# Second input buffers, masks built in two parts, other issue orders and 14 products without use in an attention + expert kernel

## The chip, the cores and the metric

The kernel runs on one core of one Trainium2 chip. The metric is the device time of one execution in microseconds; a profiled execution also has a span, from its first to its last instruction.

## The reference, cut to what matters

Eight batches of 128 tokens by 512 features, all fp32. Each batch goes through a chain of products:

```python
c   = x @ cond_weight[id].T                  # one of 8 weights of 512x512, chosen by batch
q, k, v = c @ Wq, c @ Wk, c @ Wv             # 32 query heads, 8 key/value groups, head size 16
q, k = rope(q), rope(k)
ctx = softmax(causal(q k^T) / 4) @ v
x1  = x + ctx @ Wo
y   = x1 @ W2.T + 0.5 * (x1 @ lora_A[id2]) @ lora_B.T
out = x1 + y @ W_base.T + b_base + 2 * (two of 8 rank-16 experts of y, softmax gated)
```

## The kernel before, in words

A program of five hand-ordered instruction streams: `sp` (SyncE, all DMAs), `pool` (GpSimd), `act` (ScalarE), `dve` (VectorE) and `pe` (TensorE). Each stream is a written-out list of steps such as `split_c(3)`. A step waits on semaphores for its inputs and then runs; an engine executes its list strictly in that order. Nothing else sets the order of the work.

**Precision.** Each fp32 operand is split into `hi` (a rounded copy in fp32r, made by ScalarE) and `lo` (value minus `hi`, made by VectorE or GpSimd). TensorE then does three products for one: hi*hi, hi*lo, lo*hi.

**Setup.** `warm_up(16)` multiplies the identity 16 times on TensorE and waits for `tables_made` >= 1, the identity that GpSimd builds in `tables()`. `fuse(0)` to `fuse(9)` multiply the second condition's weight into the expert weights once; each writes one of two banks, and `fuse(n)` waits until `fuse(n-2)` or `fuse(n-1)` was split out by `split_fused` on ScalarE and VectorE. `owns()` on VectorE builds small selection tables from the identity, with bf16 copies of the mask factors (`here`, `ident_b`, `after`); its count of 12 lets the first `mask` go.

**Per batch f.** `load_condition(f)` brings the batch's 1 MB weight (`cond_raw`) and 256 KB turned input (`xt_raw`). ScalarE (`split_xt`, `split_condition`) makes the hi parts, GpSimd the lo parts. TensorE: `condition(f)` (12 products of 512 columns), `transpose_c`, `project_q/kv_high/low`, `transpose_qk`, `scores_late` (the later half of the queries) and `scores_early`. The softmax needs maxima: VectorE `maxima_*`, `double_*`, TensorE `turn_maxima`, VectorE `spread_maxima`, TensorE `less_maxima`, then ScalarE `exp_late`/`exp_early`. Then `context`, `project_out`, `transpose_x1`, `ffn_high/low`, `ffn_rank`, `project_low`, `choose_experts`, `gate_hidden`, `transpose_hidden`, `finish`. The TensorE list weaves the front part of batch f with the rear part of batch f-2.

**The buffers.** There is one `cond_raw` and one `xt_raw`. The load of batch g waits until GpSimd has made every lo part of batch g-1 (`cond_lo`, `xt_lo`):

```python
                if g == 1:
                    sp.wait_ge(cond_lo_first, KT)
                else:
                    sp.wait_ge(cond_lo, KT * (g - 1))
                sp.wait_ge(xt_lo, g)
```

`keep_busy(n)` is defined in the tensor block before and not called there.

Of the kernel before, what the change touches and what calls it, by code (L numbers as in the profile page):

```python
# [5 lines left out]
ALU = mybir.AluOpType  # L6
# [13 lines left out]
def build_program(nc, x, x_t, cond_ids, lora_ids, cond_w_t, w_qkv, w_o, cos, sin, w2, lora_a, lora_b, ffn_t, base_bias,  # L20
# [37 lines left out]
    with ExitStack() as ctx:  # L58
# [25 lines left out]
        cond_raw = sb("cond_raw", [P, KT, D])  # L84
# [33 lines left out]


# [17 lines left out]
        xt_raw = sb("xt_raw", [P, KT, P])  # L137
# [45 lines left out]
        cond_in, xt_in, x_in, a_in = sem("cond_in"), sem("xt_in"), sem("x_in"), sem("a_in")  # L183
# [78 lines left out]
        def _(sp):  # L262
            def load_condition(g):
                n = sp.value_load(ids[0:1, g:g + 1], min_val=0, max_val=NCOND - 1)
                if g == 1:
                    sp.wait_ge(cond_lo_first, KT)
                else:
                    sp.wait_ge(cond_lo, KT * (g - 1))
                sp.wait_ge(xt_lo, g)
                sp.dma_start(cond_raw[:, :, :],  # L270
                             cond_w_t[bass.ds(n, 1), :, :].rearrange("a (k p) o -> p (a k) o", p=P)
                             ).then_inc(cond_in, 16)
                sp.dma_start(xt_raw[:, :, :], x_t[g:g + 1, :, :].rearrange("a (k p) s -> p (a k) s", p=P)
                             ).then_inc(xt_in, 16)
# [20 lines left out]
            def first_loads():  # L295
# [3 lines left out]
                for k in range(KT):  # L299
                    sp.dma_start(stage_ffn[:, k, :], ffn_t[k * P:(k + 1) * P, :]).then_inc(ffn_in[k], 16)  # L300
                sp.dma_start(xt_raw[:, :, :], x_t[0:1, :, :].rearrange("a (k p) s -> p (a k) s", p=P)
                             ).then_inc(xt_in, 16)
                sp.wait_ge(ids_in, 32)
                n = sp.value_load(ids[0:1, 0:1], min_val=0, max_val=NCOND - 1)
                for k in range(KT):
                    sp.dma_start(cond_raw[:, k:k + 1, :], cond_w_t[bass.ds(n, 1), k * P:(k + 1) * P, :]
                                 .rearrange("a p o -> p a o")).then_inc(cond_first_in[k], 16)
# [25 lines left out]
            load_a(2)  # L333
            load_condition(5)
            load_a(3)
            store(0)
            load_x(3)
            load_condition(6)
            store(1)
            load_x(4)  # L340
            load_a(4)
            load_condition(7)
            store(2)
            store(3)
            load_a(5)
            load_x(5)
            load_a(6)
# [10 lines left out]
        def _(pool):  # L358
# [22 lines left out]
            def split_xt(g):  # L381
                pool.wait_ge(xt_hi, g + 1)
                pool.tensor_tensor(xt.lo[:, :, :], xt_raw[:, :, :], f32(xt.hi[:, :, :]), ALU.subtract  # L383
                                   ).then_inc(xt_lo, 1)

            def split_condition(g, k):
                pool.wait_ge(cond_hi, KT * g + k + 1)
                pool.tensor_tensor(cond_w.lo[:, k, :], cond_raw[:, k, :], f32(cond_w.hi[:, k, :]), ALU.subtract  # L388
# [49 lines left out]
            split_condition(1, 1)  # L438
            split_condition(1, 2)
            split_condition(1, 3)  # L440
            split_condition(2, 0)
            split_condition(2, 1)
            add_rotated(1, rope_q, 0, D)
            add_rotated(1, rope_k, D, KV)
            split_xt(2)
            split_condition(2, 2)
            split_condition(2, 3)
            split_output(0)
            split_output(1)
            split_output(2)  # L450
            split_output(3)
            split_condition(3, 0)
            split_experts()
            split_condition(3, 1)
            split_xt(3)
            add_rotated(2, rope_q, 0, D)
            split_a(0)
            add_rotated(2, rope_k, D, KV)
            split_condition(3, 2)
            split_condition(3, 3)  # L460
            add_bias(0)
            split_condition(4, 0)
            split_condition(4, 1)
            split_xt(4)
            add_rotated(3, rope_q, 0, D)
            add_x_base(0)
            add_rotated(3, rope_k, D, KV)
            split_condition(4, 2)
            split_a(1)
            split_condition(4, 3)  # L470
            split_a(2)
            split_condition(5, 0)
            add_out(0)
            split_condition(5, 1)
            add_bias(1)
            add_rotated(4, rope_q, 0, D)
            add_rotated(4, rope_k, D, KV)
            add_x_base(1)
            split_condition(5, 2)
            split_xt(5)  # L480
            split_condition(5, 3)
            add_out(1)
            split_xt(6)
            split_condition(6, 0)
            add_bias(2)
# [4 lines left out]
            split_a(3)  # L490
            add_x_base(2)
            split_condition(6, 3)
            add_out(2)
            split_condition(7, 0)
            add_bias(3)
            add_x_base(3)
            split_condition(7, 1)
            add_out(3)
            add_rotated(6, rope_k, D, KV)
            split_a(4)  # L500
            add_rotated(6, rope_q, 0, D)
            split_condition(7, 2)
            split_xt(7)
            split_condition(7, 3)
            add_bias(4)
            split_a(5)
            add_rotated(7, rope_q, 0, D)
            add_rotated(7, rope_k, D, KV)
            add_x_base(4)
            add_out(4)  # L510
            split_a(6)
            add_bias(5)
            split_a(7)
            add_bias(6)
# [3 lines left out]
        def _(act):  # L518
# [3 lines left out]
            def split_xt(g):  # L522
                act.wait_ge(xt_in, 16 * (g + 1))
                if g > 0:
                    act.wait_ge(c_done, g)
                copy(flat(xt.hi), flat(xt_raw)).then_inc(xt_hi, 1)

            def split_condition(g, ks):
                for k in ks:
                    if g == 0:  # L530
                        act.wait_ge(cond_first_in[k], 16)
                    else:
                        act.wait_ge(cond_in, 16 * g)
                        act.wait_ge(c_done, g)
                    copy(cond_w.hi[:, k, :], cond_raw[:, k, :]).then_inc(cond_hi, 1)
# [133 lines left out]
            split_qkv(2)  # L669
            split_fused(2)  # L670
            split_qkv(3)
            split_c(0)
            split_fused(3)
            split_condition(1, range(0, 1))
            split_fused(4)
            split_xt(1)
            split_condition(1, range(1, 3))
            copy_v(0)
            split_fused(5)
            split_q(0)  # L680
            split_k(0)
            split_condition(1, range(3, 4))
            split_fused(6)
            copy_c(1)
            split_c(1)
            split_condition(2, range(0, 1))
            split_fused(7)
            split_condition(2, range(1, 2))
            copy_v(1)
            split_condition(2, range(2, 4))  # L690
            split_xt(2)
# [5 lines left out]
            split_output(0)  # L697
            split_output(1)
            exp_early(0)
            split_experts()  # L700
            split_fused(9)
            split_a(0)
            copy_c(2)
            split_output(2)
            split_c(2)
            split_output(3)
            split_condition(3, range(0, 2))
            split_context(0)
            split_xt(3)
            copy_v(2)  # L710
            exp_late(1, range(2))
            split_condition(3, range(2, 3))
            exp_late(1, range(2, PAIRS))
            split_x1(0)
            split_q(2)
            split_k(2)
            split_condition(3, range(3, 4))
            empty_left(0)
            exp_top(0)
            exp_early(1)  # L720
            split_hidden(0)
            copy_c(3)
            split_c(3)
            split_xt(4)
            empty_right(0)
            split_condition(4, range(0, 2))
            split_context(1)
            split_a(1)
# [3 lines left out]
            split_condition(4, range(2, 3))  # L732
            split_x1(1)
            split_k(3)
            split_condition(4, range(3, 4))
            split_q(3)
            split_a(2)
# [4 lines left out]
            split_condition(5, range(0, 1))  # L742
            copy_c(4)
            split_condition(5, range(1, 2))
            split_c(4)
            split_context(2)
            empty_right(1)
# [3 lines left out]
            split_condition(5, range(2, 3))  # L751
            split_xt(5)
# [1170 lines left out]
```

## Time and profile before

| | |
|---|---|
| median of 3 runs | 230.97 us |
| lowest, highest | 229.81, 232.29 us |
| the profiled execution | 230.24 us, its span 228.5 us |
| mean granted TensorE clock | 0.983 of full |
| busy: TensorE, VectorE, ScalarE, GpSimd | 208.4, 170.5, 111.6, 93.8 us |

A busy time is the sum over the span in which the engine had an instruction running. The 1.74 us between time and span lie outside the first and the last instruction. Section 4 of the profile gives a chain: the work that ended last, followed back through what released it.

### The profile page before, as it was taken

Reading aid. Unit: us, or ns where it says so; the run is one execution under the profiler, and the core shown is the slowest. Engines: PE = TensorE matmul, PEld = TensorE weight load, DVE = VectorE, ACT = ScalarE, POOL = GpSimd, SP = SyncE. Lnnn points to the kernel's source line nnn. Section 1 sums busy time; section 2 is a strip of 40 time slices with the busy share of each in tenths; the row PEclk is TensorE's granted clock in tenths of the full one; section 3 lists DMA queues with packets and bytes.
Section 4 is the critical chain, followed back from the end, with each engine's and each line's share of the span. In section 5 each row is a group of like instructions: output and inputs, shape, how many; then the busy total and the mean of one; then the engine's idle time right before and its main releaser. Section 6 shows DMA issues by size and latency. Waiting matters only on the chain.

```text
span 228.5 us, 4740 instructions
## 1 busy us (share of the span) xinstructions
PE 208.4 (91%) x1687; PEld 163.2 (71%) x1687; DVE 170.5 (75%) x476; ACT 111.6 (49%) x255; POOL 93.8 (41%) x106
## 2 busy tenths in 40 slices
PE   6899949999899999999999599999999989699994
PEld 6778948786578777768787387867877766367784
DVE  1799492964988697968786587598769799867863
ACT  4697542667483457542743375529552641403210
POOL 6200670476986039408480639275820342001120
PEclk9999999999999999999999999999999999769999
DMA  5999707005102700361027002611200030003011
GB/s 134 345 402 353 265 0 232 3 0 180 52 0 59 230 2 6 80 222 46 1 57 262 8 1 57 214 65 46 60 11 3 1 92 14 1 0 95 0 47 46
DMA packets 18411, 21.11 MB, mean 92 GB/s; under 512 B 5844, under 2 KB 9940, under 8 KB 18388
## 3 DMA queue, kind: packets, MB, share of 16 engines
q1 hardware_dynamic: 18388, 20.81, 28.7%
q8 instruction: 13, 0.21, 0.4%
q14 instruction: 10, 0.08, 0.1%
HBM read 18.71 MB, written 2.10 MB: 91 GB/s over the span
## 4 chain that ended last, share of the span: by engine, by line
PE 63%; DVE 14%; ACT 7%; DMA 6%; issue 4%; SPq 3%; POOL 2%; DVEq 0%; POOLq 0%; ACTq 0%
PE bank L1347 12%; PE bank L1348 10%; PE bank L1352 9%; DMA xt_raw<-x_t 4%; PE bank L1442 3%; PE bank L1458 3%; DVE max_both L902 3%; PE bank L1372 3%; PE bank L1383 3%; PE bank L1358 3%; PE bank L1418 3%; DMA stage_b<-w 3%; ACT late L520 3%; PE bank L1460 2%; PE bank L1459 2%
## 5 line engine op out<-in xcount | busy, mean ns | idle before, releaser
L388 POOL TENSOR_TENSOR cond_w_lo<-cond_raw,cond_w_hi 128x512 fp32r<-128x512 f32 x28 | 35.9, 1290 | 44.5 <-ACT cond_w_hi L520 44.4
L407 POOL TENSOR_TENSOR rope_b<-rope_a,rope_b 128x512 f32<-128x512 f32 (+1 forms) x16 | 15.0, 946 | 30.6 <-DVE rope_b L997 30.6
L1347 PE MATMUL bank<-qkv_w_hi,c_t_hi 128*128 128x512 f32 (+1 forms) x64 | 21.3, 349 | 3.1 <-DVE c_t_lo L831 3.1
L902 DVE TRANSPOSE_TENSOR_REDUCE max_both<-bank 128x16 f32<-128x512 f32 x32 | 20.1, 684 | 5.1 <-PE bank L1392 5.1
L1347 PE MATMUL bank<-fused_w_hi,late 128*128 128x324 f32 (+2 forms) x68 | 21.1, 324 | 2.0 <-ACT late L520 2.0
L520 ACT ACTIVATE cond_w_hi<-cond_raw 128x512 fp32r<-128x512 f32 x32 | 19.6, 628 | 3.6 <-DMA cond_raw<-cond_w_t 2.4
L641 ACT ACTIVATE stage_a<-bank 128x512 f32<-128x512 f32 x32 | 16.6, 602 | 8.0 <-PE bank L1418 7.9
L1348 PE MATMUL bank<-qkv_w_lo,c_t_hi 128*128 128x512 f32 (+1 forms) x64 | 20.5, 336 | 0.0
L1348 PE MATMUL bank<-fused_w_lo,late 128*128 128x324 f32 (+2 forms) x68 | 19.9, 306 | 0.0
L1458 PE MATMUL bank<-cond_w_hi,xt_hi 128*128 128x512 f32 x32 | 13.5, 422 | 3.3 <-DVE q_t_lo L1029 2.5
L383 POOL TENSOR_TENSOR xt_lo<-xt_raw,xt_hi 128x512 fp32r<-128x512 f32 x8 | 10.3, 1288 | 15.0 <-ACT xt_hi L520 15.0
L520 ACT ACTIVATE late<-bank 128x512 fp32r<-128x512 f32 (+1 forms) x16 | 7.0, 437 | 19.2 <-PE bank L1583 11.6
L1347 PEld LDWEIGHTS bank<-qkv_w_hi,c_t_hi 128*128 128x128 f32 x64 | 12.0, 188 | 6.0 <-DVE c_t_lo L831 4.3
L1347 PEld LDWEIGHTS bank<-fused_w_hi,late 128*128 128x128 f32 x68 | 12.8, 188 | 4.2 <-issue 3.5
L520 ACT ACTIVATE stage_b<-bank 128x324 f32<-128x324 f32 (+1 forms) x10 | 5.2, 519 | 19.5 <-PE bank L1573 9.9
L1347 PE MATMUL bank<-shared,late 128*128 128x512 f32 x32 | 14.3, 446 | 0.0
L402 POOL TENSOR_TENSOR late<-a_raw,late 128x128 fp32r<-128x128 f32 x8 | 3.7, 462 | 24.7 <-ACT late L520 24.7
L1352 PE MATMUL bank<-qkv_w_hi,c_t_lo 128*128 128x512 f32 (+1 forms) x64 | 13.7, 338 | 0.0
L1348 PE MATMUL bank<-shared,late 128*128 128x512 f32 x32 | 13.5, 421 | 0.0
L416 POOL TENSOR_TENSOR x_bias<-x,bias_row 128x512 f32<-128x512 f32 x8 | 10.3, 1287 | 7.8 <-DVE out_sb L1118 7.8
L909 DVE TRANSPOSE_TENSOR_REDUCE bank<-bank 128x8 f32<-128x256 f32 x32 | 11.7, 433 | 2.4 <-PE bank L1392 1.9
L1352 PE MATMUL bank<-fused_w_hi,late 128*128 128x324 f32 (+2 forms) x68 | 13.4, 319 | 0.0
(168 smaller groups left out, 583.4 us busy)
## 6 DMA issues: line engine op xcount, KB each, us to landing
cond_raw<-cond_w_t SPq DMA_DIRECT2D x7, 1024.0 KB, 5.9
xt_raw<-x_t SPq DMA_DIRECT2D x8, 256.0 KB, 6.4
x_nat<-x SPq DMA_DIRECT2D x8, 256.0 KB, 2.7
out<-out_sb SPq DMA_DIRECT2D x8, 256.0 KB, 2.0
stage_a<-w_qkv SPq DMA_DIRECT2D x4, 384.0 KB, 7.0
stage_d<-ffn_t SPq DMA_DIRECT2D x4, 324.0 KB, 4.3
cond_raw<-cond_w_t SPq DMA_DIRECT2D x4, 256.0 KB, 5.3
stage_b<-w SPq DMA_DIRECT2D x4, 256.0 KB, 6.1
```

The source lines that it names most:

```text
L383: pool.tensor_tensor(xt.lo[:, :, :], xt_raw[:, :, :], f32(xt.hi[:, :, :]), ALU.subtract).then_inc(xt_lo, 1)
L388: pool.tensor_tensor(cond_w.lo[:, k, :], cond_raw[:, k, :], f32(cond_w.hi[:, k, :]), ALU.subtract).then_inc(cond_lo, 1)
L407: pool.tensor_tensor(qk[:, at:at + w], rope_a[:, at:at + w], rope_b[:, at:at + w], ALU.add).then_inc(qk_ready, 1)
L416: pool.tensor_tensor(x1_bias[:, :], x1[:, :], bias_row[:, :], ALU.add).then_inc(x1b_ready, 1)
L520: return nc.scalar.activation(out, in_, ACT.Copy, scale=scale)
L641: nc.scalar.activation(probs_t[j][:, LATE:QKV], s_ps[j][:, :], ACT.Exp).then_inc(exped, 1)
L902: nc.vector.tensor_reduce(max_both[:, j, :, :].rearrange("p a b -> p (a b)"), s_ps[j][:, :].rearrange("p (b s) -> p b s", s=TILE), AX_X, A ...
L909: nc.vector.tensor_reduce(max_block(t, 1)[:, j, :], s_ps[j][:, 0:LATE].rearrange("p (b s) -> p b s", s=TILE), AX_X, ALU.max, apply_transpo ...
L1347: nc.tensor.matmul(out, lhs.hi[:, k, :], rhs.hi[:, k, cols], start=(k == 0), stop=False)
L1348: nc.tensor.matmul(out, lhs.hi[:, k, :], rhs.lo[:, k, cols], start=False, stop=False)
L1352: mm = nc.tensor.matmul(out, lhs.lo[:, k, :], rhs.hi[:, k, cols], start=False, stop=(last and k == KT - 1))
L1458: nc.tensor.matmul(y_ps[:, :], xt.hi[:, k, :], cond_w.hi[:, k, :], start=(k == 0), stop=False)
```

## The change

Two buffers each for the weight and the turned input; the second weight buffer is the first part of `stage_d`, the stage of the `ffn_t` weights. The context of a batch uses another part of it. A load then waits for the splits of batch g-2, and the load of batch 1 for the last `ffn_t` split. `owns()` is cut into `owns_sums()` and `owns_copies()`, which now follow `split_q(0)`. All five lists get new orders. `keep_busy` is narrowed from 384 to 256 columns, and is called with 14 between `less_maxima(7, 0)` and `scores_early(7)`; its result in bank `d_ps` is read by nobody.

```diff
-        cond_raw = sb("cond_raw", [P, KT, D])
+        cond_raw = [sb("cond_raw", [P, KT, D]), stage_d[:, 0:KT * D].rearrange("p (k n) -> p k n", k=KT)]
+        xt_raw = [sb(f"xt_raw{i}", [P, KT, P]) for i in range(2)]
@@ load_condition(g)
                 if g == 1:
+                    sp.wait_ge(ffn_lo, KT)
+                elif g == 2:
                     sp.wait_ge(cond_lo_first, KT)
                 else:
-                    sp.wait_ge(cond_lo, KT * (g - 1))
-                sp.wait_ge(xt_lo, g)
+                    sp.wait_ge(cond_lo, KT * (g - 2))
+                if g > 1:
+                    sp.wait_ge(xt_lo, g - 1)
@@ order of the DMA queue
             load_condition(3)
+            load_condition(4)
+            load_x(1)
             load_a(1)
-            load_x(1)
-            load_condition(4)
+            load_condition(5)
@@ order of GpSimd, its start
+            split_xt(0)
             tables()
-            split_xt(0)
             split_condition(1, 0)
+            split_condition(1, 1)
             split_xt(1)
+            split_condition(1, 2)
...
+            add_x_base(4)
+            add_rotated(7, rope_k, D, KV)
             split_a(5)
             add_rotated(7, rope_q, 0, D)
-            add_rotated(7, rope_k, D, KV)
@@ order of ScalarE
-            split_condition(0, range(0, 3))
+            split_condition(0, range(0, 4))
             split_fused(0)
             split_second(0)
-            split_condition(0, range(3, 4))
             split_second(1)
-            split_fused(1)
             split_second(2)
             split_second(3)
             split_qkv(0)
+            split_fused(1)
             copy_c(0)
...
+            split_x1(5)
             split_k(7)
-            split_x1(5)
@@ order of VectorE
             rotate_q(0)
             rotate_k(0)
-            owns()
+            split_fused(4)
+            split_fused(5)
             split_q(0)
+            owns_sums()
+            owns_copies()
+            split_fused(6)
             split_k(0)
-            split_fused(5)
-            split_fused(6)
+            split_fused(7)
             split_c(1)
             maxima_late(0)
@@ keep_busy
-                    nc.tensor.matmul(d_ps[:, 0:D - P], ident_b[:, :],
-                                     ident_b[:, :].unsqueeze(1).broadcast_to([P, PAIRS - 1, P]), start=True, stop=True)
+                    nc.tensor.matmul(d_ps[:, 0:2 * P], ident_b[:, :],
+                                     ident_b[:, :].unsqueeze(1).broadcast_to([P, 2, P]), start=True, stop=True)
@@ order of TensorE
             fuse(6)
             condition(1)
+            fuse(7)
+            transpose_c(1)
             scores_late(0)
-            transpose_c(1)
-            fuse(7)
             project_kv_high(1)
-            project_kv_low(1)
             project_q_high(1)
             turn_maxima(0, 0)
+            project_kv_low(1)
             project_q_low(1)
...
             scores_early(6)
+            transpose_x1(5)
             transpose_qk(7)
-            transpose_x1(5)
...
             less_maxima(7, 0)
+            keep_busy(14)
             scores_early(7)
+            transpose_hidden(5)
             project_out_high(6)
-            transpose_hidden(5)
             turn_maxima(7, 1)
+            finish_high(5)
             project_out_low(6)
             less_maxima(7, 1)
-            finish_high(5)
+            finish_low(5)
             transpose_x1(6)
```

`warm_up(16)` stays the first step of TensorE. The first steps of ScalarE stay as well: the split of the expert factor, four `split_ffn`, then `split_xt(0)`.

## Rows read from the trace of the kernel before

**Rows 1.** The page, first part: busy time of each engine

```profile
PE 208.4 (91%) x1687; PEld 163.2 (71%) x1687; DVE 170.5 (75%) x476; ACT 111.6 (49%) x255; POOL 93.8 (41%) x106
```

**Rows 2.** TensorE's order of time, start to batch 1 (start, us, line, idle before)

```profile
1.93 5.64 PE L1634 MATMUL bank<-ident 128*128 128x128 f32 x32 [1.93 <-POOL ident L364]
7.33 0.39 PE L1625 MATMUL bank<-shared,lora_bw_hi 128*128 128x324 f32 x1
...
15.90 0.31 PE L1625 MATMUL bank<-shared,late 128*128 128x324 f32 x1
...
22.98 0.40 PE L1348 MATMUL bank<-qkv_w_lo,c_t_hi 128*128 128x512 f32 x1
...
23.45 0.39 PE L1348 MATMUL bank<-qkv_w_lo,c_t_hi 128*128 128x512 f32 x1
...
34.26 0.47 PE L1458 MATMUL bank<-cond_w_hi,xt_hi 128*128 128x512 f32 x1 [2.48 <-DVE q_t_lo L1029]
...
38.37 0.66 PE L1358 MATMUL bank<-ident,turn 128*128 128x128 f32 x4
...
45.57 0.50 PE L1418 MATMUL bank<-max_rows,pick_max 32*128 32x512 f32 x4 [0.41 <-DVE max_rows L952]
```

**Rows 3.** GpSimd's order of time, its start and 29 to 33 us

```profile
0.74 0.20 POOL L360 MEMSET ident<- 128x128 f32 x1 [0.29 <-POOLq L1916]
...
9.90 1.29 POOL L383 TENSOR_TENSOR xt_lo<-xt_raw,xt_hi 128x512 fp32r<-128x512 f32 x1 [4.79 <-ACT xt_hi L520]
...
29.14 3.97 POOL L388 TENSOR_TENSOR cond_w_lo<-cond_raw,cond_w_hi 128x512 fp32r<-128x512 f32 x3
```

**Rows 4.** VectorE's order of time, parts of owns() and the first maxima

```profile
30.44 1.36 DVE L855 CAST here<-diagonal 128x32 bf16<-128x32 f32 x2
...
31.92 1.28 DVE L860 CAST ident_b<-ident 128x128 bf16<-128x128 f32 x1
33.12 0.28 DVE L861 CAST after<-later 128x256 bf16<-128x256 f32 x1
...
40.31 2.50 DVE L902 TRANSPOSE_TENSOR_REDUCE max_both<-bank 128x16 f32<-128x512 f32 x4
```

**Rows 5.** The chain that ended last, around 118 us

```profile
118.69 8.48 DMA xt_raw<-x_t
```

**Rows 6.** TensorE's order of time, its longer stops between 126 and 186 us

```profile
129.60 0.50 PE L1347 MATMUL bank<-qkv_w_hi,c_t_hi 128*128 128x512 f32 x1 [2.31 <-DVE c_t_lo L831]
...
185.36 0.39 PE L1347 MATMUL bank<-fused_w_hi,late 128*128 128x324 f32 x1 [0.86 <-ACT late L520]
```

**Rows 7.** TensorE's order of time, the last batch's scores

```profile
195.70 0.51 PE L1418 MATMUL bank<-max_rows,pick_max 32*128 32x512 f32 x4 [1.20 <-DVE max_rows L952]
197.22 2.04 PE L1383 MATMUL bank<-q_t_hi,k_pad_hi 32*128 32x256 f32 x4 [1.01 <-ACT stage_a L641]
...
201.09 0.63 PE L1347 MATMUL bank<-shared,late 128*128 128x512 f32 x1
201.51 0.63 PE L1348 MATMUL bank<-shared,late 128*128 128x512 f32 x1
...
205.41 0.39 PE L1418 MATMUL bank<-max_rows,pick_max 32*128 32x256 f32 x4 [0.40 <-DVE max_rows L952]
```

**Rows 8.** ScalarE's order of time: the last `exp_late`

```profile
196.56 2.06 ACT L641 ACTIVATE stage_a<-bank 128x512 f32<-128x512 f32 x4 [6.62 <-PE bank L1418]
```

**Rows 9.** Windows of TensorE: stretch, length, busy (count), granted clock, DMA share, GB/s

```profile
196.00:197.00 1.00, 0.21 (x4) 0.94 0.00 0
197.00:203.00 6.00, 5.79 (x27) 0.50 0.00 1
...
15.90:34.26 18.36, 14.91 (x95) 1.00 0.65 219
...
57.00:194.00 137.00, 130.80 (x1154) 1.00 0.22 67
```

More of the change, by code:

```diff
@@ L451, in _ @@
             split_output(3)
-            split_condition(3, 0)
-            split_experts()
[L454 to L460, printed above, removed]
+            add_rotated(2, rope_q, 0, D)
+            add_rotated(2, rope_k, D, KV)
+            split_xt(3)
+            split_a(0)
+            split_condition(3, 3)
+            split_experts()
             add_bias(0)
+            split_a(1)
+            add_rotated(3, rope_k, D, KV)
+            add_rotated(3, rope_q, 0, D)
+            add_x_base(0)
             split_condition(4, 0)
@@ L697, in _ @@
             split_output(0)
+            split_experts()
             split_output(1)
             exp_early(0)
-            split_experts()
-            split_fused(9)
[L702 to L707, printed above, removed]
+            split_output(2)
+            split_output(3)
+            copy_c(2)
+            split_condition(3, range(0, 2))
+            split_c(2)
+            split_condition(3, range(2, 3))
+            split_a(0)
+            split_condition(3, range(3, 4))
+            split_fused(9)
+            split_xt(3)
             split_context(0)
-            split_xt(3)
             copy_v(2)
             exp_late(1, range(2))
-            split_condition(3, range(2, 3))
             exp_late(1, range(2, PAIRS))
             split_x1(0)
+            split_k(2)
             split_q(2)
-            split_k(2)
-            split_condition(3, range(3, 4))
+            split_a(1)
             empty_left(0)
@@ L720, in _ @@
             exp_early(1)
+            split_condition(4, range(0, 1))
             split_hidden(0)
@@ L723, in _ @@
             split_c(3)
-            split_xt(4)
+            split_condition(4, range(1, 3))
+            split_context(1)
             empty_right(0)
-            split_condition(4, range(0, 2))
-            split_context(1)
-            split_a(1)
             copy_v(3)
@@ L731, in _ @@
             exp_late(2, range(2, PAIRS))
-            split_condition(4, range(2, 3))
+            split_condition(4, range(3, 4))
             split_x1(1)
             split_k(3)
-            split_condition(4, range(3, 4))
             split_q(3)
-            split_a(2)
+            split_xt(4)
             empty_left(1)
@@ L741, in _ @@
             split_hidden(1)
-            split_condition(5, range(0, 1))
             copy_c(4)
-            split_condition(5, range(1, 2))
+            split_xt(5)
             split_c(4)
+            split_condition(5, range(0, 2))
+            empty_right(1)
+            split_a(2)
             split_context(2)
-            empty_right(1)
             copy_v(4)
@@ L750, in _ @@
             exp_late(3, range(2, PAIRS))
-            split_condition(5, range(2, 3))
-            split_xt(5)
+            split_condition(5, range(2, 4))
             split_x1(2)
@@ L755, in _ @@
             split_q(4)
-            split_condition(5, range(3, 4))
+            split_a(3)
             empty_left(2)
@@ L792, in _ @@
             split_x1(4)
-            split_xt(7)
             split_k(6)
+            split_condition(7, range(2, 3))
             split_q(6)
-            split_a(5)
+            split_condition(7, range(3, 4))
             empty_left(4)
@@ L799, in _ @@
             exp_early(5)
+            split_a(5)
             split_hidden(4)
```

255 lines of the change are left out of this document (123 added, 132 removed).

## The prediction

> **What bounds the kernel now.** I read the page first. TensorE is busy for 208.4 us of the 228.5 us span, 91%; no other engine comes over 75% [rows 1]. So the first question for each edit is whether it takes away or adds time in which TensorE waits. I then read TensorE's order of time for every stop with its releaser, and windows of it for what a stretch holds of work. Between 57 and 194 us it is busy for 130.80 of 137.00 us [rows 9]: the middle can give back 6.2 us at most, whatever the new orders do. The larger reserves lie at the two ends. Up to 34.26 us TensorE has 1.93 us ahead of the warm-up, short stops, and one of 2.48 us ahead of `condition(1)` [rows 2]. Near the end it stops for 1.20 and 1.01 us ahead of and behind `less_maxima(7, 0)` [rows 7], and from just before 197 us its granted clock is 0.50 (0.94 on the mean of the microsecond before), the lower of its two levels, 1.2 GHz, up to 203 us at least [rows 9].
>
> **The setup: TensorE starts late.** This is the part that I weigh most. GpSimd now runs `split_xt(0)` ahead of `tables()`. That step waits for the hi part of ScalarE, whose first steps did not move; it began at 9.90 and took 1.29 us, so it is over at about 11.15 [rows 3] (steps overlap by 0.04). The identity comes from `tables()`. Its first memset began at 0.74 and TensorE's warm-up at 1.93, 1.19 later [rows 2, 3]. The warm-up thus begins at 11.15 + 1.19 = 12.34 instead of 1.93. Everything of TensorE is queued behind it; ScalarE's `split_fused(0)` and what stands behind that wait for TensorE in turn. From the start of the warm-up to the first `fuse` product were 7.33 - 1.93 = 5.40 us [rows 2], so the first `fuse` comes at 17.74, 10.4 us late.
>
> What of it is absorbed? Two 512-column products take 23.45 - 22.98 = 0.47 us [rows 2], one 0.235, and one of 324 columns by the ratio 0.149. `fuse(0)` and `fuse(1)` are 24 of the latter, 3.6 us; `condition(0)` is 12 of the former, 2.8 us. Their inputs are there by then, so they end at 17.74 + 6.4 = 24.1. Before, this point was 15.90 [rows 2]: 8.2 us late. From 15.90 to 34.26 TensorE worked for 14.91 of 18.36 us [rows 9, 2]. If none of those stops is left, `condition(1)` begins at 24.1 + 14.9 = 39.0, 4.7 us late. I take this, since `split_q(0)`, for which it waited 2.48 us, now stands ahead of `owns` in VectorE's list.
>
> Then the masks. `condition(1)`, `fuse(7)` and `transpose_c(1)` now stand ahead of `scores_late(0)`: 12 x 0.235 + 12 x 0.149 = 4.6 us, so `transpose_c(1)` begins at 43.6 (38.37 before) [rows 2]. VectorE's first maxima began 40.31 - 38.37 = 1.94 us behind that [rows 2, 4]; `scores_late(0)`, of about 1 us, fits in between. From 45.6 the chain of maxima to `less_maxima(0, 0)` took 45.57 - 40.31 = 5.3 us, about 0.5 of it a `split_fused` that is now done ahead: 50.4, against 45.57 [rows 2, 4]. The setup costs 4.8 us. From here to 194 us TensorE is almost without stops, so this is kept to the end.
>
> The bounds of this term: below, 0 us if all 10.4 us were hidden, which needs more stops than the rows hold; above, 4.8 + 2.5 if a new stop replaces the 2.48. The warm-up itself has 16 products at mostly the lower level; if all of them ran there (at twice the time of the upper) it would be up to 1.4 us longer, an estimate from the 5.40 us in which the rate changed only near the end.
>
> In `owns` two rows stand out: the `ident_b` cast of 128 columns took 1.28 us and the two `here` casts 1.36 us, while GpSimd ran three subtractions from 29.14 to 33.11; the `after` cast of 256 columns, just behind them, took 0.28 us [rows 3, 4]. In the new order GpSimd has nothing to do while `owns` runs (its next splits wait for `condition(1)`), so `split_k(0)` may come some 2.5 us sooner. The Trainium skill (SBUF — State Buffer, Who interferes with whom) says that a cast can take the port pair that VectorE shares with GpSimd, and that the second to issue fully blocks; the rows agree. By it `scores_late(0)` is free of `owns`; with the old durations it would begin at about 44.6 instead of 44.2. Both lie ahead of the split of batch 1's turned condition, so the sum stays.
>
> **Two buffers: the stop at 129.60 goes.** The load for batch 5 could be issued only when GpSimd had finished batch 4's splits. The chain holds its transfer for 8.48 us from 118.69 [rows 5], and ScalarE, waiting for it, held back the split of the turned condition that stands behind it in its list. TensorE stopped for 2.31 us [rows 6]. With the second buffer the load goes out a batch sooner. What could be late next is VectorE, which runs the maxima of batch 4 ahead of that split. It was idle for 2.5 us before it, so it can be done by the time at which TensorE gets free, 129.60 - 2.31 = 127.29. I take -2.3 us; bounds 0 and -2.4. DMA issue is not on the path: queue SP issues the same number of transfers.
>
> **Order of the rear part: the stop at 185.36.** `transpose_x1(5)` and ScalarE's `split_x1(5)` now come ahead of the query/key transposes and of `split_k(7)`. The 0.86 us stop [rows 6] falls to the 0.2 us with which the other rounds show this handover: -0.7 us. Bounds: -0.86, and +1 if the query sum, now third behind the key sum and `split_a(5)` on GpSimd, comes late. The other moves (mids of rounds 1 to 4) I cost at nothing: TensorE's list there has 6.2 us of stops in all, 3.2 of them counted above, and the steps moved have slack of 0.5 us or more in front of their users. For their cover gone I allow +1.5 us, and for stops that they remove -1.5.
>
> **The 14 products.** No row has such a bf16 product with all rows. The nearest is the 512-column one, 0.235 us at the upper and 0.42 at the lower level [rows 2, 7]; half of that is 0.12 and 0.21. They begin behind `less_maxima(7, 0)`, near 196.15. At the upper level they last 1.7 us, to 197.8. `scores_early(7)` used to begin at 197.22, but its first pass is paced by ScalarE's four exponentials, which end at 198.62 [rows 7, 8]. So they cost nothing there: that is their cover. At the lower level they would last 3.0 us, to 199.15: +0.5. If the cover were gone, +1.7.
>
> What they may bring is the clock. It fell when 1.20 and 1.01 us of idle time lay within 2.7 us [rows 7, 9]. The single stops of 2.48 and 2.31 us did not make it fall (1.00 around both) [rows 2, 6, 9]. With the products only the 1.20 is left. At the upper level the first pass still ends near 198.7, two more passes and the mask take 0.7, to 199.4; `project_out_high(6)` 8 x 0.235 = 1.9, with a transpose ahead, to 201.4; `turn_maxima`, `finish_high(5)` and `project_out_low(6)` 1.5, to 202.9. VectorE has the spread ready by 202.6. `less_maxima(7, 1)` comes at 202.9, against 205.41 [rows 7]. That is -2.5 us; the chain behind it (exponentials, context, output) keeps its length. Bounds: -2.5 and +0.5.
>
> **Sum.** 230.24 (span 228.5 + 1.74 around it) + 4.8 - 2.3 - 0.7 - 2.5 = 229.5 for an execution like the profiled one. The median shown is 0.73 above that execution, and so I forecast 229.5 + 0.7 = 230.2 us, 0.3% under the median. A measurement of this kernel can tell about 1%, 2.3 us, from no change.
>
> **The rivals.**
> *The clock falls all the same.* The 1.20 us stop is left and the scores behind it use a quarter of the rows at a time. For it: the clock is a matter of two short stops, so 14 products more may be too little. Then -2.5 turns into +0.5, 3.0 us more: 233.2. The rows bear out a fall after short stops in a row, and none after a longer single one. The Trainium skill (TensorE: Matmul & The Clock Gate, What's actually happening) says that the default is the throttled state and that activity releases it; it would have the products keep the upper level.
> *The setup has a new bound, slower.* ScalarE stands at `split_fused(0)` until `fuse(0)` ends, at 19.5. Only then come four splits of the second weight, four of the projections' and the copies around them. Before, these ran while TensorE stopped. If they hold `fuse(2)`, `fuse(4)` or the projection by 2.5 us more, and the warm-up is longer by 1.4, the time is 230.2 + 3.9 = 234.1. It decides for slower from 3.1 us on. Against it: the last of the projection splits comes at 29.7 by my count, and is wanted only then.
> *The late start is hidden, faster.* The chain of before runs through transfers, ScalarE and VectorE in the setup, which speaks for slack on TensorE there. If the start costs nothing, 230.2 - 4.8 = 225.4; if half, 227.8. Against it: the 14.91 us of work behind 15.90 cannot shrink.
> *It doesn't do what it says.* If the second buffer changes nothing, since another stop takes the place of the 2.31: 232.5.
>
> **How the numbers follow.** The forecast with its errors has 0.50. The clock rival 0.17, of which a third goes over +1%. The setup rival 0.12. The hidden start 0.16. The buffer that brings nothing 0.05, within 1%. Of the forecast's 0.50 some 0.10 lies below -1% (unseen small stops removed) and 0.03 above. Faster: 0.16 + 0.10 = 0.26. Slower: 0.12 + 0.06 + 0.03 = 0.21. Within 1%: 0.53. The range reaches from 226.8, the middle of a half hidden start, to 234.0; it leaves out full hiding and the worst setup.
>
> **What would show it.** In the profile after: the first TensorE product near 12.3 and the first `fuse` near 17.7; `condition(1)` near 39; `less_maxima(0, 0)` near 50.4; no stop over 1 us where batch 5's or 6's turned condition is used; casts of `owns` of 0.3 us or less; granted clock 1.00 from the 14 products to the end, and 8 products of `project_out_high(6)` in 1.9 us. Wrong would be a first product near 2 us, a stop over 2 us between 18 and 39, or windows with 0.50 around the last scores.

## The result: 230.69 us, 0.9% slower

| | before | after |
|---|---|---|
| median of 20 runs each | 229.76 us (226.69 to 232.29) | 230.69 us (229.64 to 231.26) |
| profiled execution: time / span / mean clock | 230.24 / 228.5 / 0.983 | 229.64 / 227.9 / 1.000 |
| instructions | 4740 | 4767 |

The ratio is 1.0092, 95% interval 1.0066 to 1.0118. It leaves out of either kernel the runs over 1.5% above its fastest, which are none of after's and nine of before's 20, though the experiments below show such executions to be ordinary ones of before. With all runs in, the medians have the ratio 1.0040, 0.93 us; an estimate from resampling the two lists of 20 puts that difference between 0.0 and 1.9 us. So after is slower, by 0.4 to 0.9%. The two profiled executions alone would say the opposite, 0.3% faster. That is the point of this case: the profile of before is one draw from a spread of 5.6 us, and it was not a typical one.

The page of after, busy time of each engine (answers to [rows 1]). TensorE is busy 3.4 us less, though it runs 14 products more; the granted clock of the windows below says why:

```profile
PE 205.0 (90%) x1701; PEld 162.0 (71%) x1701; DVE 169.2 (74%) x476; ACT 111.1 (49%) x255; POOL 94.6 (41%) x106
```

TensorE's order of time after, start to batch 1 (answers to [rows 2]; start, us, line, and in brackets the stop before it and what ended it):

```profile
12.90 5.56 PE L1639 MATMUL bank<-ident 128*128 128x128 f32 x32 [12.90 <-POOL ident L370]
18.22 0.39 PE L1630 MATMUL bank<-shared,lora_bw_hi 128*128 128x324 f32 x1
...
36.92 0.33 PE L1508 MATMUL bank<-ident,rope_b 128*128 128x128 f32 x1 [0.40 <-POOL rope_b L413]
...
45.95 0.39 PE L1352 MATMUL bank<-qkv_w_hi,c_t_hi 128*128 128x256 f32 x1 [0.26 <-DVE c_t_lo L833]
...
50.63 0.51 PE L1423 MATMUL bank<-max_rows,pick_max 32*128 32x512 f32 x4
```

The bracket of the first row tells of the start: TensorE waits 12.90 us for the identity, where it waited 1.93. No stop over 0.4 us follows up to the last of these rows, `less_maxima(0, 0)`, which comes at 50.63, against 45.57 before: +5.1 us.

GpSimd's start after (answers to [rows 3]). The identity's memset stands behind `xt_lo`, which itself waits for ScalarE:

```profile
10.26 1.28 POOL L389 TENSOR_TENSOR xt_lo<-xt_raw,xt_hi 128x512 fp32r<-128x512 f32 x1 [9.81 <-ACT xt_hi L526]
11.49 0.20 POOL L366 MEMSET ident<- 128x128 f32 x1
...
12.24 0.61 POOL L370 TENSOR_SCALAR_AFFINE_SELECT ident<-ident 128x128 f32<-128x128 f32 x1 [0.16 <-POOL here L368]
```

VectorE's `owns` casts after (answers to [rows 4]):

```profile
38.35 0.69 DVE L1033 SCALAR_TENSOR_TENSOR q_t_lo<-bank,q_t_hi 128x512 fp32r<-128x512 f32 x1 [0.83 <-ACT q_t_hi L526]
...
40.28 0.27 DVE L859 CAST here<-diagonal 128x32 bf16<-128x32 f32 x2
...
40.65 0.22 DVE L864 CAST ident_b<-ident 128x128 bf16<-128x128 f32 x1
40.79 0.29 DVE L865 CAST after<-later 128x256 bf16<-128x256 f32 x1
```

TensorE's order of time after, the rear (answers to [rows 6] and [rows 7]):

```profile
186.76 0.39 PE L1352 MATMUL bank<-fused_w_hi,late 128*128 128x324 f32 x1 [0.23 <-ACT late L526]
...
197.30 0.51 PE L1423 MATMUL bank<-max_rows,pick_max 32*128 32x512 f32 x4 [1.28 <-DVE max_rows L956]
197.74 1.70 PE L1644 MATMUL bank<-ident_b 128*128 128x256 bf16 x14
199.37 1.29 PE L1388 MATMUL bank<-q_t_hi,k_pad_hi 32*128 32x256 f32 x4
...
201.15 0.48 PE L1352 MATMUL bank<-shared,late 128*128 128x512 f32 x1
...
203.07 0.27 PE L1413 MATMUL bank<-ident,max_four 128*128 128x128 f32 x1
...
204.76 0.39 PE L1423 MATMUL bank<-max_rows,pick_max 32*128 32x256 f32 x4
```

Windows of TensorE after (length, busy, granted clock, DMA share, GB/s; answers to [rows 9]):

```profile
197.00:203.00 6.00, 5.55 (x47) 1.00 0.00 1
203.00:204.00 1.00, 1.00 (x8) 1.00 0.00 0
57.00:194.00 137.00, 133.44 (x1192) 1.00 0.21 63
```

The clock stays at 1.00, the upper level, where it was 0.50; the stretch from 197 to 203 us holds 47 instructions instead of 27. From 57 to 194 us TensorE is busy 2.6 us more of the 137 us.

Following three landmarks through both profiles: at `less_maxima(0, 0)` after is 5.1 us behind; at `less_maxima(7, 0)` 1.6 us behind (197.30 against 195.70), so the middle gave back 3.5; at `less_maxima(7, 1)` 0.65 us ahead (204.76 against 205.41), so the products gave 2.25. The span ends 0.6 us ahead.

### The profile page after: what moved, and what is told of

Read it like the earlier page. It is cut to its first block, busy times and chain, and to the rows that moved or that the text cites. A ratio compares the mean times of both kernels' runs of the same rounds, so it can differ in the third digit from the quotient of the medians.

```text
span 227.9 us, 4767 instructions
## 1 busy us (share of the span) xinstructions
PE 205.0 (90%) x1701; PEld 162.0 (71%) x1701; DVE 169.2 (74%) x476; ACT 111.1 (49%) x255; POOL 94.6 (41%) x106
## 4 chain that ended last, share of the span: by engine, by line
PE 79%; DVE 7%; ACT 5%; DMA 2%; issue 2%; POOL 1%; SPq 1%; DVEq 0%; POOLq 0%; ACTq 0%
PE bank L1352 13%; PE bank L1357 12%; PE bank L1353 11%; PE bank L1463 4%; PE bank L1447 4%; PE bank L1464 3%; PE bank L1465 3%; PE bank L1363 3%; PE bank L1423 3%; PE bank L1377 3%; PE bank L1630 2%; PE bank L1639 2%; DMA stage_d<-ffn_t 2%; PE bank L1631 2%; PE bank L1632 2%
## 5 line engine op out<-in xcount | busy, mean ns | idle before, releaser
L394 POOL TENSOR_TENSOR cond_w_lo<-stage_d,cond_w_hi 128x512 fp32r<-128x512 f32 x16 | 21.2, 1336 | 21.9 <-ACT cond_w_hi L526 21.8
L413 POOL TENSOR_TENSOR rope_b<-rope_a,rope_b 128x512 f32<-128x512 f32 (+1 forms) x16 | 14.1, 898 | 38.1 <-DVE rope_b L1001 38.1
L394 POOL TENSOR_TENSOR cond_w_lo<-cond_raw,cond_w_hi 128x512 fp32r<-128x512 f32 x12 | 15.3, 1285 | 13.4 <-ACT cond_w_hi L526 13.4
L422 POOL TENSOR_TENSOR x_bias<-x,bias_row 128x512 f32<-128x512 f32 x8 | 10.3, 1288 | 18.1 <-DVE out_sb L1122 17.9
L1639 PE MATMUL bank<-ident 128*128 128x128 f32 x32 | 5.6, 354 | 12.9 <-POOL ident L370 12.9
L389 POOL TENSOR_TENSOR xt_lo<-xt_raw,xt_hi 128x512 fp32r<-128x512 f32 x8 | 10.8, 1346 | 11.7 <-ACT xt_hi L526 11.7
L833 DVE TENSOR_TENSOR late<-bank,late 128x512 fp32r<-128x512 f32 (+1 forms) x16 | 7.7, 481 | 9.8 <-ACT late L526 9.8
L1639 PEld LDWEIGHTS bank<-ident 128*128 128x128 f32 x32 | 5.4, 266 | 12.9 <-POOL ident L370 12.9
L526 ACT ACTIVATE late<-stage_d 128x512 fp32r<-128x512 f32 x8 | 5.1, 635 | 17.8 <-DVE stage_d L982 17.8
L654 ACT ACTIVATE stage_a<-bank 128x256 f32<-128x256 f32 x32 | 9.7, 391 | 8.0 <-PE bank L1423 8.0
```

The source lines that it names most:

```text
L389: pool.tensor_tensor(xt.lo[:, :, :], xt_raw[g % 2][:, :, :], f32(xt.hi[:, :, :]), ALU.subtract).then_inc(xt_lo, 1)
L394: pool.tensor_tensor(cond_w.lo[:, k, :], cond_raw[g % 2][:, k, :], f32(cond_w.hi[:, k, :]), ALU.subtract).then_inc(cond_lo, 1)
L413: pool.tensor_tensor(qk[:, at:at + w], rope_a[:, at:at + w], rope_b[:, at:at + w], ALU.add).then_inc(qk_ready, 1)
L422: pool.tensor_tensor(x1_bias[:, :], x1[:, :], bias_row[:, :], ALU.add).then_inc(x1b_ready, 1)
L526: return nc.scalar.activation(out, in_, ACT.Copy, scale=scale)
L1639: nc.tensor.matmul(d_ps[:, 0:P], ident[:, :], ident[:, :], start=True, stop=True)
```

## The experiments

"Span" is the first to the last instruction, "outside" the rest of the time; both are medians of the same runs. The row of before holds its 46 executions beside the experiments. The ratios are formed as in the section above, each against the executions of before taken on the same chip. e1 to e4 ran on one chip, e5 to e8 on a second, e9 to e12 on a third, e13 to e16 on a fourth; the medians of before there are 228.91, 229.41, 228.41 and 228.70 us, so differences between kernels of different groups carry some tenths of a microsecond of that.

| kernel | median us (range, runs) | ratio to before, 95% | span | outside | clock |
|---|---|---|---|---|---|
| before | 229.05 (226.61–232.82, 46) | | 227.3 | 1.79 | 0.968 to 0.992 |
| after | 230.69 (229.64–231.26, 20) | 1.0092 (1.0066–1.0118) | 228.05 | 2.47 | 1.00 |
| e1 | 222.90 (222.41–223.28, 4) | 0.9725 (0.9645–0.9806) | 220.35 | 2.5 | 1.00 |
| e2 | 231.84 (230.65–232.89, 4) | 1.0110 (1.0009–1.0211) | 230.05 | 1.80 | 0.983 to 0.993 |
| e3 | 228.33 (225.81–230.02, 10) | 0.9958 (0.9902–1.0014) | 225.55 | 2.66 | 0.992 to 1.00 |
| e4 | 237.12 (235.68–238.35, 4) | 1.0328 (1.0233–1.0422) | 235.35 | 1.77 | 0.984 to 0.993 |
| e5 | 223.75 (223.49–224.36, 4) | 0.9801 (0.9707–0.9894) | 221.95 | 1.78 | 0.983 to 0.992 |
| e7 | 228.19 (226.8–229.15, 10) | 0.9985 (0.9935–1.0035) | 226.4 | 1.77 | 0.975 to 0.991 |
| e8 | 227.14 (225.86–227.64, 10) | 0.9936 (0.9889–0.9982) | 224.8 | 2.49 | 0.992 to 1.00 |
| e9 | 224.19 (223.61–224.62, 4) | 0.9822 (0.9786–0.9858) | 221.7 | 2.5 | 0.998 to 1.00 |
| e13 | 222.10 (221.63–222.44, 4) | 0.9728 (0.9654–0.9802) | 220.3 | 1.79 | 0.992 to 1.00 |
| e14 | 225.98 (224.42–226.18, 4) | 0.9872 (0.9789–0.9955) | 223.3 | 1.86 | 0.984 to 0.992 |
| e15 | 223.05 (222.54–223.59, 4) | 0.9768 (0.9691–0.9844) | 220.35 | 2.77 | 1.00 |
| e16 | 223.17 (223.07–223.4, 4) | 0.9772 (0.9698–0.9846) | 221.3 | 1.88 | 1.00 |

**The late start (e1, e4).** e1 is after with the two GpSimd steps in their old order; e4 is before with that exchange alone.

```
 e1 (after)                 e4 (before)
-split_xt(0)               -tables()
 tables()                   split_xt(0)
+split_xt(0)               +tables()
```

> The changed kernel with one edit: GpSimd builds the identity tables ahead of split_xt(0) again. Theory A (the late start is carried to the end): warm-up near 1.9 us, condition(1) near 34 instead of 39 us, total 4.5 to 5 us below the changed kernel, about 226 us, ratio to before near 0.98. Rival B (the setup's later waits absorb the start in any case, something else costs the 0.9%): within 1 us of the changed kernel, 229.7 to 231.

> The kernel before with one edit: split_xt(0) ahead of tables() on GpSimd. Warm-up near 12.9 us. Theory A: 10.9 us late at the warm-up; its own stops ahead of 34 us absorb 1.5 to 3 us of the 4.5 in them, and the owns() stop of 2.48 us ahead of condition(1) stays, since the old order has owns() ahead of split_q(0): 6 to 8 us slower, 236 to 238 us. Rival B (absorbed): 230 to 232 us.

TensorE's start and landmarks in e1:

```profile
1.93 6.08 PE L1639 MATMUL bank<-ident 128*128 128x128 f32 x32 [1.93 <-POOL ident L370]
...
20.64 0.41 PE L1630 MATMUL bank<-shared,late 128*128 128x324 f32 x1 [0.87 <-DVE fused_w_lo L833]
...
29.47 0.33 PE L1508 MATMUL bank<-ident,rope_b 128*128 128x128 f32 x1 [0.86 <-POOL rope_b L413]
...
43.18 0.50 PE L1423 MATMUL bank<-max_rows,pick_max 32*128 32x512 f32 x4
```

The start costs 7.7 us of span in the new orders (228.05 - 220.35) and 8.0 in the old ones (235.35 - 227.3): of the 11 us by which TensorE starts later, 3 are absorbed. In e1 `less_maxima(0, 0)` comes at 43.18, 2.4 us ahead of before's 45.57. So the +5.1 of the setup is 7.5 of late start less 2.4 that the new setup orders bring. e1's first expectation, 4.5 to 5 us, took the net term for the price of the start and missed; e4's, 236 to 238 us, held. The stops of 0.87 and 0.86 us that e1 shows are among what the late start absorbs: in after the first is gone and the second 0.40.

**The setup orders (e7, e8, e9).** e7 is before with only the second buffers and their waits; e8 adds the 14 products; e9 adds one exchange in VectorE's list.

```
 e9 against e8 (VectorE)
 rotate_k(0)
-owns()
 split_q(0)
+owns()
```

> The kernel before with the second buffers for condition weights and turned inputs and their waits, in the old orders, without the products. Theory A': the stop behind batch 5's transfer goes where it was; since it was there in only part of the executions, the median falls by 0.5 to 1.5 us against before, less than 2.3, and the upper runs go. Rival (as the prediction had it, a full 2.3 us in each execution): ratio 0.990 or lower.

> The kernel before with the second buffers and the 14 products, in the old orders. Theory A': both sources of scatter are gone, so the runs lie within 1.5 us of each other, at 225.5 to 227 us; the two effects add up. Rival: the products cost 0.5 to 1 us when no stop is there to hide them, 227.5 to 229.

> The kernel before with second buffers, the 14 products, and owns() behind split_q(0) in VectorE's list. In the profile of the run without this last edit the clock fell to its lower level right behind the 2.53 us stop ahead of condition(1) near 34 us. Theory A'' (each stop of over 2 us can bring the clock down, in a part of the executions, so that the kernel before scatters): the stop shrinks to 0.8 us or less, the clock is 1.00 throughout, the median is 1.5 to 2.5 us below 227.1, and the runs lie within 1.6 us. Rival (the scatter comes from transfers or from outside the span): median at most 1.7 us lower, range as wide as in the run before, with the clock's fall still there in one place.

e7 has 0.9 us less span than before (1.2 against the 19 executions of before on its own chip), but the interval of its ratio includes 1: the second buffers alone are not clear of the scatter. In e7 `condition(1)` waits as in before [rows 2], and at the end of that stop the clock falls. TensorE's order of time and its windows in e7:

```profile
34.34 0.76 PE L1466 MATMUL bank<-cond_w_hi,xt_hi 128*128 128x512 f32 x1 [2.53 <-DVE q_t_lo L1037]
```

```profile
33.00:34.00 1.00, 0.00 (x0) 0.89 0.00 0
34.00:35.00 1.00, 0.67 (x2) 0.50 0.38 72
35.00:38.00 3.00, 3.00 (x10) 0.63 0.97 337
```

In e9 the first product of `condition(1)` has no bracket, and a stop of 0.64 us for the weight's split is all that is left:

```profile
31.33 0.47 PE L1466 MATMUL bank<-cond_w_hi,xt_hi 128*128 128x512 f32 x1
...
34.31 0.50 PE L1466 MATMUL bank<-cond_w_hi,xt_hi 128*128 128x512 f32 x1 [0.64 <-POOL cond_w_lo L394]
```

e9 has 2.95 us less span than e8. In the profiles of the two, `less_maxima(0, 0)` comes at 43.58 against 46.78. e8's stop there is 2.53 us and its clock falls in it, too (0.79 from 33 to 34 us, 0.50 from 34 to 35). It is the only fall in e8's profile. What it costs can be estimated from e8's ten runs: eight at a mean clock of 0.992 have spans of 224.7 to 225.1 us, two at 1.00 have 223.0 and 223.5, some 1.6 us less. So `owns()` behind `split_q(0)` is the valuable part of the new orders: it removes most of the stop, and the fall of the clock. The same fall stands against the second buffers in e7: the 0.9 us are net of it in the executions that have it, as the profiled one does.

Two of the three expectations missed: e8's time lies 0.14 us above its 225.5 to 227 and its runs 1.8 us apart instead of 1.5, since the source of scatter near 34 us was still there; e9 gained more than the 1.5 to 2.5 us expected. e1 has 1.35 us less span than e9: what all the other new orders bring together. No run takes them apart.

**The products (e2, e5, e3, e15, e16).** e2 is after without them, e5 is e1 without them, e3 is before with them, e15 and e16 are e1 with 8 and 28.

```
 less_maxima(7, 0)
-keep_busy(14)          e2 (from after), e5 (from e1); e3 adds it to before
+keep_busy(8)           e15;   keep_busy(28) in e16
 scores_early(7)
```

> The changed kernel without the 14 products ahead of scores_early(7). Theory A (they keep the clock at its upper level): in part or most of the executions the granted clock falls near 198 us for some 7 us and the time is up to 2.5 us longer, so the median lies 0.5 to 2.5 us above the changed kernel and the spread widens to over 2 us. Rival C (the products bring nothing, the clock would hold anyway): within 0.5 us of the changed kernel, or 0.3 us less, with the same narrow spread.

> The changed kernel with the tables first and without the 14 products: the partner of the run with the tables first alone (222.9 us). Theory A (the products are worth what the clock's fall costs, less nothing): the granted clock falls near 190 us and the time is 1 to 2.5 us above 222.9, 224 to 225.4. If the products only happened to help in the late-started kernel: within 0.5 us of 222.9.

> The kernel before with the 14 products of 256 columns at the same place and nothing else. Theory A: granted clock 1.00 to the end, less_maxima(7, 0) to less_maxima(7, 1) some 2.5 us shorter than in the profile of before; since the kernel before has the fall in only part of its executions, its median falls by 1 to 2.5 us, to 227.3 to 228.8, and its upper runs of 231 and 232 go. Rival C: 229.8 within 0.5 us.

> The changed kernel with the tables first and 8 products instead of 14. Theory P (products at that place, in proportion or at all): time minus span 1.8 to 2.8, between or as with 14. Theory N: as many instructions as the program had plus 16, between the two or at one of the ends. On the clock: if 8 products, some 0.95 us, fill enough of the 1.01 us stop, the granted clock stays at 1.00 and the span at 220.3; if not, 221 to 222 with a mean clock of 0.99.

> The changed kernel with the tables first and 28 products instead of 14. On the path: 28 products last 3.3 us from the end of less_maxima(7, 0), 1.0 us past the time at which ScalarE's fourth exponential lets the scores go on, so the span is 1.0 to 1.7 us longer than 220.3. Time minus span: with theory N longer than 2.5 at the median, up to 3.5; with theory P as with 14 or longer, too; if the effect is one of two states, 1.74 to 3.0 as with 14.

e2, TensorE's order of time and windows. The second idle stretch of 1.02 us is back, and with it the lower level:

```profile
199.22 2.04 PE L1388 MATMUL bank<-q_t_hi,k_pad_hi 32*128 32x256 f32 x4 [1.02 <-ACT stage_a L649]
```

```profile
197.00:199.00 2.00, 0.51 (x4) 0.99 0.00 0
199.00:205.00 6.00, 5.79 (x28) 0.50 0.01 1
```

In span the products give 2.0 us (after against e2), 1.6 (e1 against e5), 1.75 (e3 against before) and 1.6 (e8 against e7). In time they give 1.15, 0.85, about 0.7 and 1.05: in each pair the time outside the span is 0.7 to 0.9 us longer with them. e3's ratio alone is not clear of the scatter, its interval includes 1, and e5's expectation of 1 to 2.5 us of time missed by a little. From `less_maxima(7, 0)` to `less_maxima(7, 1)` it is 7.5 us in the profiles of after, e1, e3, e8 and e9, and 8.9 to 10.3 in those of e2, e5, e7, e14 and the five of before, so what the products bring depends on the execution that they are compared with. Eight do for the clock, which is 1.00 in e15, at the same span of 220.35 us as fourteen; fewer were not tried. Twenty-eight cost 0.95 us of span, since they outlast the exponentials that hide them. The rows of e15 and of e16:

```profile
190.26 1.05 PE L1644 MATMUL bank<-ident_b 128*128 128x256 bf16 x8
191.33 1.85 PE L1388 MATMUL bank<-q_t_hi,k_pad_hi 32*128 32x256 f32 x4
```

```profile
190.53 3.23 PE L1644 MATMUL bank<-ident_b 128*128 128x256 bf16 x28
193.69 0.40 PE L1388 MATMUL bank<-q_t_hi,k_pad_hi 32*128 32x256 f32 x4
```

In e16 the four score products take 0.40 us together, as nothing is left for them to wait for.

**Before, four more times (e6, e10, e11, e12).** The kernel unchanged, to see whether its profile was typical.

> The kernel before, unchanged, profiled once more. The profile of before had a transfer of batch 5's turned input of 8.48 us and a stop of 2.31 us behind it, and a clock that fell near 197 us. Theory A': the stop is a matter of the execution, so here it is under 1.5 us, while the clock falls again; span 226 to 228. Rival (both are fixed properties of the kernel): span 228.5 within 0.5, with the same stop of 2.3 us.

> The kernel before once more. Theory A'': the clock's falls differ from execution to execution: at the last scores near 197 us, behind the 2.48 us stop near 34 us, behind the 2.3 us stop near 129 us, or at none; the stop near 129 us varies from under 1 to 2.3 us. Rival: the same picture as in both looks so far, one fall near 197 us and a stop of 2.2 us.

> The kernel before once more, as in the look before this one: falls of the clock at another place or at none, and a stop near 129 us of another length, against the same picture each time.

> The kernel before once more, as in the two looks before this one: falls of the clock at another place or at none, and a stop near 129 us of another length, against the same picture each time.

| execution | us | span | mean clock | transfer of batch 5's turned input | stop where batch 5's turned condition is used | where the clock fell |
|---|---|---|---|---|---|---|
| profile of before | 230.24 | 228.5 | 0.983 | 8.48 | 2.31 | last scores |
| e6 | 229.15 | 227.4 | 0.983 | 8.31 | 2.15 | last scores |
| e10 | 231.3 | 229.5 | 0.977 | 8.22 | 2.06 | near 34 us and last scores |
| e11 | 227.11 | 225.3 | 0.992 | 6.35 | 0.16 | last scores, shorter |
| e12 | 228.82 | 227.1 | 0.985 | 6.59 | 0.42 | last scores |

The rows of that transfer and that stop in e11, where it is nearly gone, the two `less_maxima` of batch 7, and the windows of its last scores:

```profile
118.43 6.35 DMA xt_raw<-x_t
```

```profile
127.21 0.50 PE L1347 MATMUL bank<-qkv_w_hi,c_t_hi 128*128 128x512 f32 x1 [0.16 <-DVE c_t_lo L831]
...
193.34 0.50 PE L1418 MATMUL bank<-max_rows,pick_max 32*128 32x512 f32 x4 [1.20 <-DVE max_rows L952]
...
202.28 0.39 PE L1418 MATMUL bank<-max_rows,pick_max 32*128 32x256 f32 x4 [0.41 <-DVE max_rows L952]
```

```profile
195.00:197.00 2.00, 1.67 (x15) 0.81 0.00 0
197.00:203.00 6.00, 5.59 (x34) 0.78 0.00 0
```

And e10, behind a stop of 2.47 us that is the same as in [rows 2]:

```profile
33.87 0.47 PE L1458 MATMUL bank<-cond_w_hi,xt_hi 128*128 128x512 f32 x1 [2.47 <-DVE q_t_lo L1029]
```

```profile
34.00:35.00 1.00, 1.00 (x4) 0.75 0.48 137
35.00:38.00 3.00, 3.00 (x8) 0.51 1.03 365
```

The stop that the second buffer removes is over 2 us in three executions of five and under half a microsecond in two. In all five it is the length of the transfer less 6.2 us, and so it is in e3, the kernel before with the products (6.73 and 0.57 us): the stop is the part of the transfer that nothing covers. Why the transfer is shorter in some executions is open. The clock fell at the last scores in all five, near 34 us in one. e6's expectation, a stop under 1.5 us, missed; e10 to e12 showed the differences that were expected of them. Over the 46 executions before's time runs with its clock, from 226.6 us at 0.992 to 232.8 us at 0.968; after's 20 spans lie within 227.2 to 228.9 at a clock of 1.00 (0.999 in one).

**The time outside the span (e13, e14).** e13 is e1 with `warm_up(9)` for `warm_up(16)`, which brings it back to 4739 instructions while the 14 products stay. e14 is e5 with `warm_up(23)`: no products, but 4767 instructions.

> The changed kernel with the tables first and a warm-up of 9 instead of 16: 14 products kept, 28 fewer instructions at the start. Theory N (the number of instructions lengthens the time outside the span): time minus span back to 1.72 to 1.85 in each run. Theory P (the products at their place do): 2.0 to 3.0 with a median near 2.5, as with 16. Span 220.3 within 1 us in both.

> The changed kernel with the tables first, no products, and a warm-up of 23 instead of 16: 28 more instructions at the start. Theory N: time minus span 1.74 to 3.0, median near 2.5. Theory P: 1.72 to 1.85. Span 221.7 to 223 in both.

e13 has the products and 1.74 to 1.84 us outside; e14 has none and 1.76, 3.58, 1.90 and 1.82. So the products as such don't lengthen it. All kernels with 4739 or 4740 instructions lie at 1.72 to 1.85; e15 with 4755 at 2.5 to 2.9; those with 4767 or 4768 between 1.7 and 3.6, all but e14 with medians near 2.5; e16 with 4795 at 1.87 to 1.90. The number of instructions alone does not decide it either: by it e14 was expected to have a median near 2.5 and e16 one above that, and they have 1.86 and 1.88. The cause stays open. e14's span is also 1.35 us longer than e5's: the longer warm-up is not free.

e13 has the lowest median of all, 222.10 us, 2.7% under before by its ratio; its interval and e1's overlap almost wholly.

## Why the prediction missed

The forecast was 230.2 us and 0.3% faster; it came out at 230.69 and 0.9% slower. The time was 0.5 us off, the comparison 1.2 points. That the time is so near is luck: the base was 1.2 us too high (230.97 for before's median, 229.76 over 20 runs), and that hid 1.2 of the 1.6 us by which the change's terms, -0.7 together, lay below the measured +0.93.

**The late start.** Warm-up at 12.90 (12.34 said), first `fuse` at 18.22 (17.74), `condition(1)` at 39.30 (39.0). Of the 0.56 us at the warm-up, 0.3 is that `xt_lo` came later, with ScalarE's `xt_hi` that it waits for; the rest is the `affine_select` that writes the identity, which took 0.61 us. `less_maxima(0, 0)` came at 50.63 (50.4). The setup cost 5.1 us where 4.8 was said, by the mechanism that was said, and e1 and e4 show its gross price. The rival with a new bound in the setup is out, as no stop over 0.4 us follows there.

**The casts of `owns`.** The two `here` casts together 0.27, `ident_b` 0.22 and `after` 0.29 us (0.3 or less said), with GpSimd idle from 38.11 to 46.28 us; `here` and `ident_b` had taken 1.36 and 1.28 beside its subtractions. The Trainium skill (SBUF — State Buffer, Who interferes with whom) says that a cast can take the port pair shared with GpSimd, and that the second to issue blocks; both profiles agree with it.

**Middle and rear order.** -3.5 us together on the profiled pair (-3.0 said). The stop at batch 5's condition is gone, the handover at 186.76 costs 0.23 (0.2 said), and the rest was not traced to single stops.

**The products.** They took 1.70 us (1.7 said), hidden, and the clock stayed at 1.00; the rival in which it falls anyway is out, and so are the hidden start and the buffer that brings nothing. On the profiled pair the tail gained 2.25 us (-2.5 said). In span, over several runs, 1.6 to 2.0, and in time only 0.7 to 1.15.

**The step that failed** is the sum's base: "230.24 (span 228.5 + 1.74 around it)", and "The median shown is 0.73 above that execution, and so I forecast 229.5 + 0.7". The four terms were read off one execution of before, and then the whole was moved up by the distance of three runs' median. Over 46 executions, the median span of before is 227.3 us, 1.2 below the profiled one. The profiled execution held the longest of the five stops at batch 5's condition, 2.31 us, together with over 6 us of lower clock; others hold less of one or both, as e11 and e12 show, and what an execution doesn't hold the change can't remove. So the terms -2.3 and -2.5 were too large against the median to which they were applied: e7 has 0.9 us less span than before, and the products give 1.6 to 2.0. The other part is a term that the sum didn't have: it carried before's 1.74 us outside the span over to after, whose median is 2.47. Put together: +5.1 - 3.5 - 2.25 = -0.65 from the landmarks of the profiled pair; +1.2 for before's typical span and +0.15 for after's (228.05 against the profiled 227.9); +0.7 outside the span. That is +1.4 us. Measured were +0.93 between the medians of 20 runs each, and +1.64 against the median of before's 46 executions. The two medians of before differ by 0.7 us themselves, so the single terms here are good to about half a microsecond. Why the time outside the span grew stays open.

A part of the prediction's reading of the clock failed too: "The single stops of 2.48 and 2.31 us did not make it fall". That was so in that execution; in e7 and e8 the clock falls at the end of the stop near 34 us, and in e10 within a microsecond behind it. It did not harm the sum of the setup, since after has neither stop, but it hid that `owns` behind `split_q(0)` was worth more than its stop.

## What to carry to other kernels

Before a stop is priced from one profile, look whether it is there in most executions: what its removal brings is nearer to its mean over the executions, here 1.4 us for a stop of 2.31. A spread of over 2% between the runs of a kernel is a reason to profile it more than once. In a list that one engine works through in order, a step that waits for a far engine must not stand ahead of a short one that another engine needs at the start: here one exchanged pair of GpSimd steps costs 7.7 us and undid all the rest. Products that only hold the clock belong under a wait that hides them: 8 did as well as 14 here, and 28 outlasted the wait.

## What the hardware showed that was not expected

- The same stop brings the clock down in one execution and not in another: 2.48 us near 34 us, clock 1.00 behind it, in before's profile; 2.47 us and 0.51 behind it in e10; 2.53 us and 0.50 in e7.
- The time outside the span differs between programs: 1.72 to 1.85 us at 4739 or 4740 instructions, 2.5 to 2.9 at 4755, up to 3.6 at 4767, 1.87 to 1.90 at 4795. Why is open.
- The transfer of batch 5's turned input differs between executions of the same kernel, 6.35 to 8.48 us, and with it, microsecond for microsecond, a stop of 0.16 to 2.31 us.
- GpSimd's `affine_select` of 128 x 128 took 0.61 us in after and 0.60 in e4, beside VectorE's subtractions, where it had taken 0.29 with VectorE idle. That VectorE is the cause was not tested by itself.
